# A two-layer network on eight cores: when the next layer's weights are loaded, when one product is gathered, where a small product is made

**Profiler page.** The page is one execution under the profiler, slowest core; times in us unless marked ns, Lnnn a source line. Parts: engine busy times, 40 slices in busy tenths (PEclk is TensorE's granted clock), DMA queues, the critical chain, the costliest instruction groups (busy, mean ns, idle before and its releaser), DMA issues. The chain is left out here.

```text
span 737.2 us, 10568 instructions; the slowest of 8 cores (731.4 to 737.2 us)
## 1 busy us (share of the span) xinstructions
PE 637.9 (87%) x3759; PEld 514.7 (70%) x3759; DVE 524.4 (71%) x834; ACT 388.5 (53%) x759; POOL 411.2 (56%) x275
## 2 busy tenths in 40 slices
PE   8997688789788977994675569799999999999998
PEld 5674475557556744772465456589999999999997
DVE  6797998999999999996899996585244233232434
ACT  2756766776786669654855764354223124132143
POOL 3299898789888988996699883473000000000000
PEclk9998999799899999998767688879999999999999
DMA  8346444345433434357423310400000000000000
GB/s 175 57 130 112 95 102 110 73 88 93 99 90 76 109 95 94 85 110 177 136 82 112 97 33 1 96 1 2 1 13 9 5 13 1 14 13 1 14 1 25
DMA packets 38692, 48.65 MB, mean 66 GB/s; under 512 B 7152, under 2 KB 37872, under 8 KB 38384
## 3 DMA queue, kind: packets, MB, share of 16 engines
q1 hardware_dynamic: 35520, 44.36, 26.3%
q10 hardware_dynamic: 3120, 3.62, 1.8%
HBM read 45.90 MB, written 2.06 MB: 65 GB/s over the span
## 5 line engine op out<-in xcount | busy, mean ns | idle before, releaser
L904 POOL TENSOR_TENSOR drive<-du,brow 128x1152 f32<-128x1152 f32 x95 | 252.3, 2656 | 8.7 <-DVE du L1016 8.7
L1005 DVE TENSOR_TENSOR_SCAN hst<-far,carry,drive 128x384 f32<-128x384 f32 x160 | 155.3, 1001 | 13.1 <-ACT far L715 13.0
L499 PE MATMUL gather<-ident,prod 128*128 128x128 f32 x864 | 126.2, 298 | 29.7 <-ACT gather L715 29.3
L715 ACT ACTIVATE far<-delta,aneg 128x384 f32<-128x384 f32 x192 | 110.7, 583 | 65.4 <-DVE hst L1005 56.3
L499 PEld LDWEIGHTS gather<-ident,prod 128*128 128x128 f32 x864 | 112.4, 155 | 41.4 <-issue 36.0
L1404 PE MATMUL wps<-xm,weights 128*128 128x144 f32 x768 | 129.3, 291 | 1.0 <-POOL tpm L1332 1.0
L879 POOL TENSOR_TENSOR prod<-hst,crow 128x384 f32<-128x384 f32 x96 | 98.5, 1026 | 52.0 <-DVE hst L1005 34.9
L1308 POOL TENSOR_SCALAR trs<-tmv 96x3 f32<-96x3 f32 x16 | 4.3, 266 | 205.9 <-DVE tmv L1618 205.3
L1404 PEld LDWEIGHTS wps<-xm,weights 128*128 128x128 f32 x768 | 108.1, 192 | 3.8 <-POOL tpm L1332 1.7
L494 PE MATMUL cps<-low,pick_r 128*128 128x384 f32 x96 | 53.0, 552 | 52.4 <-DVE prod L995 52.4
L995 DVE TENSOR_TENSOR prod<-hst,cps 128x768 f32<-128x768 f32 x96 | 89.0, 927 | 5.0 <-issue 3.4
(11 more groups left out here) (223 smaller groups left out, 1170.3 us busy)
## 6 DMA issues: line engine op xcount, KB each, us to landing
brow<-rows_dram SPq DMA_DIRECT2D x96, 192.0 KB, 3.2
crow<-crows_dram SPq DMA_DIRECT2D x96, 192.0 KB, 3.4
out_dram<-x_a SPq DMA_DIRECT2D x8, 144.0 KB, 1.8
weights<-wmm_dram ACTq DMA_DIRECT2D x1, 1024.0 KB, 9.5
weights<-wkt_dram ACTq DMA_DIRECT2D x1, 1024.0 KB, 14.3
x_a<-x_dram SPq DMA_DIRECT2D x1, 936.0 KB, 8.7
out_dram<-x_b SPq DMA_DIRECT2D x8, 72.0 KB, 2.0
weights<-wmt_dram ACTq DMA_DIRECT2D x1, 512.0 KB, 15.7
```

What stands on the lines that cost most here:

```text
L499: return nc.tensor.matmul(gather_flat[:, bass.ts(b, P)], src[:, b % ND, bass.ts(b // ND, P)], ident[:], is_transpose=True, start=(s == "ud ...
L715: nc.scalar.activation(decay[m], delta[:, par, m, :], ACT.Exp, scale=aneg[:, m, s:s + 1]).then_inc(decayed.sem, 1)
L904: nc.gpsimd.tensor_tensor(drive[:, t % RING], du[:], brow[:, t % RING, :].unsqueeze(1).broadcast_to([P, ND, TC]), ALU.mult).then_inc(drive ...
L1005: nc.vector.tensor_tensor_scan(hst[:, s % RING, m, :], decay[m], drive[:, s % RING, m, :], carry[:, s, m:m + 1] if n.off else 0.0, ALU.mul ...
```

**Starting point.**

- measured, median of 3: 739.15 us (737.85 to 739.17)
- the profiled execution: 739.0 us; span of its slowest core 737.2 us
- the eight cores' spans: 731.4 to 737.2 us
- mean granted TensorE clock, core by core: 0.930 to 0.946
- busy: TensorE, VectorE, GpSimd, ScalarE: 637.9 (87%), 524.4 (71%), 411.2 (56%), 388.5 (53%) us
- GpSimd `drive` (L904): 95 x 2656 ns
- VectorE scans (L1005), scales (L995): 240 x about 1000 ns, 96 x 927 ns
- GpSimd, an operation on 96x3 numbers (L1308): 266 ns
- `wmm`, `wkt`, `wmt`, `wtt`: size, from issue to landing: 1024, 1024, 512, 512 KB; 9.5, 14.3, 15.7, 17.3 us

**Task.**

```python
xz = jnp.einsum('bhwc,oc->bhwo', x_hwc, in_proj_w)
xin, z = jnp.split(xz, 2, axis=-1)
conv = jax.lax.conv_general_dilated(xin_c, conv_w, (1, 1), 'SAME', feature_group_count=D_INNER, ...) + conv_b
x_flat = _silu(conv)                                  # u
xp = jnp.einsum('bld,od->blo', x_flat, x_proj_w)      # dt_low, Bp, Cp
delta = jax.nn.softplus(dt_low @ dt_proj_w + dt_proj_b)
# for each of the 16 states: h_t = exp(delta A) h_{t-1} + (delta u) B_t ;  y_t = sum over states of h_t C_t
y = _selective_scan(x_flat, delta, A, Bp, Cp, D_param)  # ... + u * D_param
mu, var = out.mean(-1), out.var(-1)
out = (out - mu) * jax.lax.rsqrt(var + EPS) * ln_g + ln_b
out = out * _silu(z)
out = einsum(out, out_proj_w); fused = einsum(out, fuse_w) + fuse_b
return x + instance_norm(fused)
```

**Change tried.** Four things move; the arithmetic stays the same, apart from the order in which u D is added.

1. The loads of `wmm`, `wkt`, `wmt` and `wtt`, issued by ScalarE's queue one right behind another in state 6 of step NS-2 (= 4), are issued one at a time: in states 8 and 12 of step 4, and in states 1 and 5 of step 5.
2. `gather_up` of `ud` (u D, nine transposed blocks) moves from state 2 to state 8 of its step; state 0's product now starts the accumulation.
3. The product of -mean and 1/deviation is made by GpSimd, right behind its power of -1/2, out of a negated mean that VectorE writes beside variance + eps. VectorE's `scalar_tensor_tensor` in state 7 goes.
4. The nine taps of the third tile's convolution, 1 + 4 + 4 in states 2, 3 and 4, become 3 + 4 + 2. (The second tile's, 4 + 4 + 1 in states 0, 1 and 2, stay.)

```diff
--- before.py
+++ after.py
@@ -186,7 +186,7 @@
         dtw, pick = yt[:, 0], yt[:, 1, 0:2 * ST]
         alog, cw = (yt[:, 2, at:at + ND * k].rearrange("p (m k) -> p m k", m=ND) for at, k in ((0, ST), (ND * ST, 9)))
         st6, mv = sb("st6", [P, ND, 6]), sb("mv", [P, ND, 2])
-        rstd = sb("rstd", [P, 3, ND])
+        rstd = sb("rstd", [P, 4, ND])
         og = sb("og", [P, ND, TC])
 
         opw_a, opw_b = og[:, 0], og[0:HALF, 1]
@@ -240,7 +240,7 @@
         decayed = count("decayed", [(f"{s % ST}.{m}", "S" if s < ST else "A", 1) for s in range(AHEAD, ST + AHEAD) for m in range(ND)])
         scanned = count("scanned", [(f"{s}.{m}", "S", 1) for s in range(ST) for m in range(ND)])
         scaled = count("scaled", [(f"{s}", "S", 1) for s in range(ST)])
-        turned = [(f"{s}", "O", 1) for s in range(ST - 2, ST)] + [(s, "S", 1) for s in ["ud", *map(str, range(ST - 2))]]
+        turned = [(f"{s}", "O", 1) for s in range(ST - 2, ST)] + [(s, "S", 1) for s in [*map(str, range(6)), "ud", *map(str, range(6, ST - 2))]]
         gathered, nine = count("gathered", turned), count("nine", turned)
 
         pooled = count("pooled", [(f"{ST - 1}", "O", 1)] + [(f"{s}", "S", 1) for s in range(ST - 1)])
@@ -259,7 +259,7 @@
         yt_set = count("yt_set", [(f"{j}", "O", 1) for j in range(ND)])
         stat_set = count("stat_set", [(f"{j}", "O", 1) for j in range(ND)])
         mv_set = count("mv_set", [("x", "O", 1)])
-        veps_set, rstd_set = count("veps_set", [("x", "O", 1)]), count("rstd_set", [("x", "O", 1)])
+        veps_set, rstd_set = count("veps_set", [("x", "O", 2)]), count("rstd_set", [("x", "O", 1)])
         shift_set = count("shift_set", [("x", "O", 1)])
         normed = count("normed", [(f"{j}", "O", 1) for j in range(ND)])
         affined = count("affined", [(f"{m}", "O", 1) for m in range(ND)])
@@ -327,6 +327,7 @@
         vec = shared.vec
         small = [(sgn, d["sgn"]), (shared.b1, d["b1"]), (vec[:, :, 0:1], d["vec"][:, 0:P].rearrange("v (p o) -> p v o", o=1)),
                  (vec[0:HALF, :, 1:2], d["vec"][:, P:CH].rearrange("v (p o) -> p v o", o=1))]
+        NEXT_AT = [(NS - 2, 8), (NS - 2, 12), (NS - 1, 1), (NS - 1, 5)]
         next_loads = [(wmm, d["wmm"]), (wkt, d["wkt"]), (wmt[:, :, 0:2], d["wmt"]), (wtt[:, :, 0:2], d["wtt"])]
 
         def load(eng, what, done):
@@ -497,19 +498,20 @@
             def block(src, b, s):
 
                 return nc.tensor.matmul(gather_flat[:, bass.ts(b, P)], src[:, b % ND, bass.ts(b // ND, P)], ident[:], is_transpose=True,
-                                        start=(s == "ud" and b in (0, 4, 8)), stop=(s == ST - 1 and b in (3, 7, 8)))
+                                        start=(s == 0 and b in (0, 4, 8)), stop=(s == ST - 1 and b in (3, 7, 8)))
 
             def gather_up(n, s, at):
 
 
                 src = ud if s == "ud" else prod[:, slot(n, s)]
-                if s == "ud":
-                    pe.wait_ge(ud_set.sem, ud_set.after(n.shift(-1), "x"))
+                if s == 0:
                     if on("O", n):
                         pe.wait_ge(yt_set.sem, yt_set.after(n, f"{ND - 1}"))
                     else:
                         pe.wait_ge(mergedone, ND)
                         pe.wait_ge(xin_set.sem, xin_set.after(n.shift(-1), "2"))
+                if s == "ud":
+                    pe.wait_ge(ud_set.sem, ud_set.after(n.shift(-1), "x"))
                 else:
                     pe.wait_ge(scaled.sem, scaled.after(n, f"{s}"))
                     pe.wait_ge(pooled.sem, pooled.after(n.shift(1) if s == ST - 1 else n, f"{s}"))
@@ -527,7 +529,7 @@
                 last.then_inc(gathered.sem, 1)
 
             CONV1, CONV0 = (0, 13, CONV), (0, 15, 21, CONV)
-            WHOLE1, WHOLE2 = (0, 4, 8, 9), (0, 1, 5, 9)
+            WHOLE1, WHOLE2 = (0, 4, 8, 9), (0, 3, 7, 9)
 
             def emit(n, par):
                 X, A, S, O = on("X", n), on("A", n), on("S", n), on("O", n)
@@ -536,7 +538,7 @@
                         spread_c(n, s, par)
                     if O and s < 2:
                         gather_up(n.shift(-1), ST - 2 + s, (n, s))
-                    if S and s == 2:
+                    if S and s == 8:
                         gather_up(n, "ud", (n, s))
                     if S and s >= 2:
                         gather_up(n, s - 2, (n, s))
@@ -624,7 +626,7 @@
 
                 act.wait_ge(shift_set.sem, shift_set.after(n, "x"))
                 for j in range(ND):
-                    nc.scalar.activation(yt[:, j, :], yt[:, j, :], ACT.Identity, bias=rstd[:, 2, j:j + 1],
+                    nc.scalar.activation(yt[:, j, :], yt[:, j, :], ACT.Identity, bias=rstd[:, 3, j:j + 1],
                                          scale=rstd[:, 1, j:j + 1]).then_inc(normed.sem, 1)
 
             def take_conv(n, m):
@@ -741,8 +743,9 @@
                         silu_of_first(n, m)
                 if s == 5:
                     silus(n)
-                if n.off == NS - 2 and s == 6:
-                    load(act, next_loads, next_in)
+                if n.off >= NS - 2 and (n.off, s) in NEXT_AT:
+                    i = NEXT_AT.index((n.off, s))
+                    load(act, next_loads[i:i + 1], next_in)
                 if S and s == 6:
                     take_z(n, 0)
                 if A and s == 7:
@@ -866,6 +869,8 @@
                 pool.wait_ge(veps_set.sem, veps_set.after(n, "x"))
                 pool.wait_ge(half_set, 1)
                 nc.gpsimd.tensor_tensor(rstd[:, 1, :], rstd[:, 0, :], mhalf[:], ALU.pow).then_inc(rstd_set.sem, 1)
+                pool.wait_ge(rstd_set.sem, rstd_set.after(n, "x"))
+                nc.gpsimd.tensor_tensor(rstd[:, 3, :], rstd[:, 1, :], rstd[:, 2, :], ALU.mult).then_inc(shift_set.sem, 1)
 
             def scale_third(n, s):
 
@@ -1093,11 +1098,9 @@
                         last.then_inc(mv_set.sem, 1)
                         dve.wait_ge(mv_set.sem, mv_set.after(n, "x"))
                         nc.vector.tensor_scalar(rstd[:, 0, :], mv[:, :, 1], EPS, None, ALU.add).then_inc(veps_set.sem, 1)
+                        nc.vector.tensor_scalar(rstd[:, 2, :], mv[:, :, 0], -1.0, None, ALU.mult).then_inc(veps_set.sem, 1)
                     if S:
                         scan(n, s, ND - 1)
-                    if O and s == 7:
-                        dve.wait_ge(rstd_set.sem, rstd_set.after(n, "x"))
-                        nc.vector.scalar_tensor_tensor(rstd[:, 2, :], mv[:, :, 0], -1.0, rstd[:, 1, :], ALU.mult, ALU.mult).then_inc(shift_set.sem, 1)
                     if n.off == NS and s == 8:
                         finish(n)
                     if n.off == -1 and s == 12:
```

**Outcome.** Run time went down by 1.6%.

The changed kernel takes 727.21 us against 739.14 us, a ratio of 0.9839 (95% interval 0.982 to 0.9859): 11.9 us faster. The prediction gave 727.2 us and a range of 723.0 to 731.5.

What follows compares the result with a forecast made beforehand. It took VectorE to bound layer 0, held up only at a few places per step, with layer 1 left alone. Loads 5.8 + u D and taps 5.7 + product 0.9 - tail 0.4 = 12.0 us, so 727.2 us, between 723.0 and 731.5.

Steps and rivals of the forecast that it cites:

- each load finds the queue drained: ScalarE's queue, steps 4 and 5: with the four loads issued states apart, none stands at a full queue; minus 5.8 us.
- that term: Loads, step 4: VectorE's 8.9 us of decay waits, less 1.4, 0.78 and 0.88, leave a net excess of about 5.8 us.
- u D and the taps: Layer 0: u D later and third-tile taps earlier gain 1.05 us in steps 1 to 4, half in 0, 1 in 5; minus 5.7.
- the failed link of the prediction: Steps 1 to 4: the gain of 1.05 us survives in each if taps, ScalarE's SiLU and tables, and x_proj move up.
- TensorE has room there: State 8: TensorE was claimed to have room for u D's gather, which takes 1.14 us ahead of state 0's gather.
- The small product: State 7: removing its 1.02 us from VectorE mostly lengthens the wait for TensorE's x_proj; only step 5 gains, minus 0.9 us.
- 0.4 in the tail: In the tail, GpSimd's extra operation was to cost some 0.4 us.
- The outcome of about 745 us: Strongest slower case: ScalarE blocked again at later loads, u D in state 8 delaying scans, taps gaining nothing; chance of slower 0.03.
- its first part: At the later loads, the queue blocks ScalarE again, 5 us each, twice.
- its second part: In state 8, u D holds the scans of six steps by 1.1 us while the taps gain nothing.

**Why the time came out as forecast, and why the terms of the sum did not.**

**The main cause: ScalarE stood still while it issued the weights' loads.** Of the 11.9 us gained, the spread of the four loads brings most: alone it made the kernel 7.8 us faster (ratio 0.9895). Before, on core 7, the load of `wtt` held ScalarE 5.55 us at its issue and the small store behind it 4.93 us; meanwhile no decay was made, and VectorE, which has about 3.6 us of scans and scaling in each state (3.67 us in the median of core 7's), waited up to 4.4 us for one. Apart, no load takes over 0.6 us to issue, and VectorE's waits for decays in that stretch fell from 8.9 to 1.4 us on the core that had been slowest. That each load finds the queue drained is the reading of those lengths; the queue's depth was not measured.

**The size of that term was too low, 5.8 us against 7.8.** The prediction took it as 8.9 us of waits for decays less 1.4 that every step has, less 1.66 that VectorE would wait elsewhere. On the slowest core, from which it read its rows, step 4 became 7.1 us shorter (75.9 to 68.8 us) with the loads alone spread. The prediction had taken 0.78 us off for a wait for TensorE that another step showed in state 7, and in step 4 that wait is not there: x_proj (the six matmuls that make dt, B and C out of u) took 2.8 us in it (mean granted clock 0.77) and 3.4 in step 2 (0.63), on the same core, and with the loads spread VectorE had no wait of note for a gather there. The 0.88 us taken off for the small product were right, as it took 1.02 us in that step again; but a wait for the softplus part, which the stall had pushed up, fell from 1.2 to 0.4 us besides, and the prediction had not counted it. Up to 1.6 us more came at the end of step 5, where six matmuls of the output took 2.37 us instead of 3.98 because they fell into a faster stretch of TensorE's clock (0.89 granted instead of 0.52), which nothing in the change aims at. Over all cores the step had taken 72.2 to 76.1 us, and without the stall seven of eight take 68.6 to 69.0: the time is the worst core's, so the worst stall is what is gained.

**u D and the taps: the right place, half the size, and one wrong link.** The prediction gave them 5.7 us, about 1.05 us in each of steps 1 to 4, provided that the convolution's last tile also came sooner, for which it held the redistributed taps to be needed. Together they made the kernel 3.1 us faster (ratio 0.9958), and moving u D alone 2.6 us (0.9965); steps 1 to 3 are 0.3, 0.1 and 0.0 us longer without the taps. So the taps were not needed: u D had stood before the taps on TensorE, and its move brings them forward by itself. And the lead was not kept. The table gives when VectorE starts the scaling in a state of step 3, counted from the same point of state 0 (us, median of eight cores, worked out from the traces). Its last row is the full change with four dummy matmuls a step, whose results nobody reads, in the idle time of TensorE ahead of x_proj:

```
state                          2      6      7    next step
before                       8.46  26.21  31.09   68.59
u D moved                    7.48  25.22  30.69   68.21
u D and taps                 7.48  25.15  30.69   68.21
full change                  7.48  25.15  30.67   68.21
full change, TensorE busy    7.48  25.15  28.74   66.26
```

The 1.0 us are there in states 2 and 6, as forecast, and 0.4 us are left in state 7. There VectorE waits for a gather behind x_proj. In step 3 x_proj started 0.96 us sooner than before, but it took 3.45 us instead of 2.93 and so ended only 0.4 us sooner. Its length goes with the clock: 4.1 us where the granted clock is 0.50 over it, 2.15 us where it is 1.00. In step 3 TensorE has been idle for 4.0 us in front before the change and 3.5 us after it, while ScalarE does two SiLUs (1.16 and 1.15 us) and two table loads (1.28 us each), the granted clock falls to 0.50, and it comes back to 1.00 only within x_proj: on core 0 1.6 us behind its start before, and 3.0 us behind it after. The mean granted clock over x_proj in step 3 was 0.70 to 0.74 on six of the eight cores before, and 0.59 to 0.63 on all eight after. Step by step (median of eight cores):

```
step                                  1      2      3      4
x_proj before                       4.00   3.24   2.93   2.71
x_proj after                        3.22   3.38   3.45   3.48
granted clock over it, before       0.53   0.65   0.72   0.78
granted clock over it, after        0.66   0.63   0.61   0.61
step shorter, before to after        2.2    1.0    0.4     0    (step 4: against the loads spread alone)
```

So the failed link of the prediction is that each of steps 1 to 4 keeps 1.05 us. At an equal length of x_proj a step does come out about 1 us shorter (step 3: 68.6 less 2.9 us before, 68.2 less 3.5 after), but x_proj's own length moved by -0.8 to +0.8 us with the point at which the clock came back, and took the lead away in steps 3 and 4. That the move of u D should lengthen x_proj there, and why it does, is not shown beyond this.

With the four dummy matmuls in that gap the clock was 1.00 from the gather to the end of x_proj on all eight cores, x_proj took 2.15 us instead of 2.6 to 3.8, and the kernel 718.37 us. In the changed kernel the mean granted clock over x_proj was 0.53 to 0.81 in each of steps 0 to 4 on every core, so the clock falls anew in every one of them, and filling the five gaps gave 8.4 us, 1.2%.

**u D in state 8 is free only where the clock is full.** The prediction said that TensorE has room there. It has in the steps with x_proj in front: over u D's nine blocks the granted clock was 1.00 in steps 0 to 4 on all eight cores, they took 1.17 to 1.18 us, and VectorE did not wait for the gather behind them. In step 5, without convolution and projection, the granted clock was 0.50 in the 4.4 us ahead of u D and 0.64 over the two gathers; u D's nine blocks took 2.12 us and the product's 1.38, and VectorE waited 1.15 us behind them (core 0):

```profile
408.45 2.12 PE L500 MATMUL gather<-ident,ud 128*128 128x128 f32 x9
...
410.36 1.38 PE L500 MATMUL gather<-ident,prod 128*128 128x128 f32 x9
410.89 1.02 DVE L1010 TENSOR_TENSOR_SCAN hst<-gather,carry,drive 128x384 f32<-128x384 f32 x1 [1.15 <-PE gather L500]
```

Step 5 was to gain 1 us from u D. With u D alone moved it leads by 1.2 us up to state 7, and by nothing in state 8: the scaling comes 32.85 us after that of state 0, as before. The full change gets there at 31.97, which is the 0.9 us forecast for the product.

**The small product: the mechanism was right, and most of what its term missed is not the product's.** The prediction said that its 1.02 us on VectorE is mostly waited off behind x_proj and counts in step 5 alone, 0.9 us, less 0.4 in the tail. Moved alone it gave 1.9 us (ratio 0.9975). In step 5 VectorE reached state 8 0.9 us sooner, the size forecast; another 1.1 us came in that step's last state, where the output's six matmuls took 2.8 us instead of 3.9 in a faster stretch of TensorE's clock (0.76 granted instead of 0.54). No cost shows in the tail: the new GpSimd operation takes 0.19 us, and from the last scaling to the end the cores take 288.1 us in the median, before 288.6. The median steps 1 and 2 were 0.5 and 0.3 us shorter, but at an equal x_proj step 1 is as long as before (68.0 us with x_proj at 2.6 and 2.5 us, 69.6 and 69.5 with 4.1). In step 3 it gave nothing: state 7 is reached at 30.69 us with the product on VectorE and at 30.67 with it on GpSimd. The proof of why is the pair with TensorE kept at full clock (1.00 over the gather and x_proj): there the move is worth 4.3 us (722.65 to 718.37), 0.8 to 1.0 us a step.

**The sum was right by luck: its errors cancelled.** Loads 2.0 us too low, u D and taps 2.6 us too high, the product 1.4 us too low. Measured alone the three parts come to 7.8 + 3.1 + 1.9 = 12.8 us, and together to 11.9. The median steps show two places where the parts do not add. In the last state of step 5 each part alone gained from the faster output matmuls, 1.5, 1.3 and 1.1 us, 4.0 in all (median granted clock over them 0.88, 0.82 and 0.76, and 0.54 before); together they gained 0.9 there, once (0.70). The other way, u D and the taps alone made step 4, with the stall still in it, 1.9 us longer (76.1 instead of 74.2), and with the loads spread that loss is gone (68.9 against 68.8 without them). That is 3.1 us lost and 1.9 won, the sign and about the size of the difference; the intervals of the parts are about as large, so no more is read into it. The outcome of about 745 us that the prediction held against itself does not follow from its own terms: 10 us at the later loads and 6.6 us at u D, on the sum without the 5.7 us, give about 749.5 us. None of its first part came, as no load took over 0.6 us to issue; of its second part only step 5's wait of 1.15 us.

**What to carry to other kernels.**

Where a fast stretch ends in a wait for another engine, a saving ahead of it counts only up to that wait (of 1.0 us in state 6, 0.4 us were left in state 7 here): find the engine that ends last there, and read its own clock and its own idle time before pricing the saving. Four loads, 3 MB in all, issued back to back from an engine with work on the critical path held it for 5.55 us at the last of them here; states apart, each took at most 0.60 us in the changed kernel, so put the issues states apart (an engine that has time to stand is the other place for them, not tried here). And an idle stretch on TensorE can be paid twice, the second time in the work behind it: here, behind 3.5 us of it, the granted clock was 0.50 over the gather in steps 3 and 4, x_proj took 2.6 to 3.8 us in steps 1 to 4 instead of 2.15, and four throwaway matmuls a step were worth 8.4 us, against 11.9 us for the whole change. Last, three parts of the change each gained over 1 us at one place that none of them aims at, so a part's gain is best read step by step before it is put down to its mechanism.

**What the runs showed of the hardware.**

The product of -mean and 1/deviation on VectorE touches three numbers in each partition, and took on the slowest core before 1.02 us in steps 2, 3 and 5, 0.14 us in step 4 and 0.55 us in the tail. Its end follows GpSimd's. Step 2 and step 4 before, GpSimd and VectorE:

```profile
201.92 2.62 POOL L904 TENSOR_TENSOR drive<-du,brow 128x1152 f32<-128x1152 f32 x1
203.55 1.02 DVE L1100 SCALAR_TENSOR_TENSOR rstd<-mv,rstd 128x3 f32<-128x3 f32 x1
204.50 1.03 POOL L879 TENSOR_TENSOR prod<-hst,crow 128x384 f32<-128x384 f32 x1
```

```profile
345.77 0.14 DVE L1100 SCALAR_TENSOR_TENSOR rstd<-mv,rstd 128x3 f32<-128x3 f32 x1
345.94 1.02 POOL L879 TENSOR_TENSOR prod<-hst,crow 128x384 f32<-128x384 f32 x1 [3.65 <-DVE hst L1005]
```

GpSimd's `drive` ends at 204.54 us and the product at 204.57; in step 4 GpSimd was idle, and the product took 0.14 us. On all eight cores it is the same: where the product began inside a GpSimd operation, it ended about 0.02 us behind that operation (0.55 us in the tail and 0.66 us in step 4 of core 6 too), and where it did not, it took 0.14 us. So some 0.9 of the 1.02 us (1.02 less 0.14) are a wait that the profile counts as busy time.

The length of x_proj before the change went down from step to step on most cores (on core 0 4.07, 3.27, 2.95 and 2.72 us in steps 1 to 4, with the idle time before the gather at 4.03 us each time), and on two cores it sprang back to 4.10 us, at a granted clock of 0.50 over it. The mean granted clock over core 0's four was 0.52, 0.65, 0.72 and 0.78. The same instructions behind the same idle time thus meet the clock's return from 0.50 to 1.00 at another point of their course, and a term read in one step of one core can be 1.4 us off in another.
